# The end of full attention in a fused transformer kernel: the last batch's rows in four banks, scaling on VectorE, and GpSimd's first scatters between the steps

## What was changed

For the last batch alone, the four tiles take four PSUM banks in turn instead of one, each tile has its own buffer and statistics columns, and the transposed rows have three buffers instead of two. `f_turn` is split into `f_load`, `f_bias` and `f_turn`, so the last batch's input rows are loaded and get their bias in the last attention period. For the last batch VectorE applies g and b itself in two fused operations, and GpSimd only computes the reciprocal root. The 24 scatters of the first lot leave slot 29 and stand between these steps in `last_rows`: 3, 6, 1, 1 and 1 of them between the steps, 12 after the last `f_norm`. Batch 6's `h_turn`, `h_score` and `h_back` move into the same list.

```diff
-    if 1 <= b <= NB:
-        more.update({FT[t]: [("f_turn", b - 1, t)] for t in range(NT)})
+    if 1 <= b < NB:
+        more.update({FT[t]: [("f_load", b - 1, t), ("f_bias", b - 1, t), ("f_turn", b - 1, t)] for t in range(NT)})
...
+    if b == NB - 1:
+        for t in range(NT):
+            more[FO[t] + 1].append(("f_load", b, t))
+        more.setdefault(24, []).append(("f_bias", b, 0))
+        more.setdefault(26, []).append(("f_bias", b, 1))
...
-        out[29] += [("h_scatter", n) for n in range(*HLOT[0])]
     if b == NB:
-        for j, x in enumerate(("h_turn", "h_score", "h_back")):
-            out[10 + j].append((x, NB - 2))
+        del out[4:]
+        out[2].append(("h_turn", NB - 2))
+        out.append(last_rows(iter([("h_scatter", n) for n in range(*HLOT[0])])))
     return [x for part in out for x in part]
+
+
+def last_rows(lots):
+
+
+    b = NB - 1
+    some = lambda n: [next(lots) for _ in range(n)]
+    out = [("f_turn", b, t) for t in range(NT)] + [("f_bias", b, 2)] + some(3) + [("f_bias", b, 3)] + some(6)
+    out += [("h_score", b - 1), ("f_out", b, 0)] + some(1)
+    out += [("f_out", b, 1), ("f_norm", b, 0), ("h_back", b - 1)] + some(1)
+    out += [("f_out", b, 2), ("f_norm", b, 1)] + some(1) + [("f_out", b, 3), ("f_norm", b, 2), ("f_norm", b, 3)]
+    return out + list(lots)
...
-    k.moT = Ring([sb(f"m_oT{i}", [P, 2, P]) for i in range(2)])
-    k.zb = Ring([sb(f"m_z{i}", [P, D]) for i in range(4)])
+    k.moT = Ring([sb(f"m_oT{i}", [P, 2, P]) for i in range(3)])
+    k.zb = [Ring([sb(f"m_z{t}", [P, D])]) for t in range(NT)]
...
+    k.qF = Ring([Cell(k.ps[:, 4, :], done), Cell(k.ps[:, 5, :], done), Cell(k.ps[:, 7, :], at("m_of", NB - 1, G4 - 1)), k.qM.cells[0]])
...
+def rows_ring(k, b):
+
+    return k.qM if b < NB - 1 else k.qF
...
+            if b == NB - 1:
+                dv.scalar_tensor_tensor(z.ap[:, :], z.ap[:, :], n["mv"][:, 0, 0:1], k.mg1[:, :], ALU.subtract, ALU.mult).then_inc(*did("m_xn", b, t))
+                w.wait_ge(at("lnm_rs", b, t), at("m_xn", b, t))
+                dv.scalar_tensor_tensor(k.x2b[b][:, t, :], z.ap[:, :], n["rs"][:, 0:1], k.mb1[:, :], ALU.mult, ALU.add).then_inc(*did("m_lv", b, t))
+                continue
...
-        elif step == "f_norm":
+        elif step == "f_norm" and key[0] < NB - 1:
```

More of the change, by code:

```diff
@@ L1643, in setup_three @@
     k.qE, k.qO = Ring([k.ps[:, 4:6, :]]), Ring([k.ps[:, 7, :]])
+    done = [at("m_exp", NB - 1, G4 - 1, NT - 1, j) for j in range(2)]
+    k.qF = Ring([Cell(k.ps[:, 4, :], done), Cell(k.ps[:, 5, :], done), Cell(k.ps[:, 7, :], at("m_of", NB - 1, G4 - 1)), k.qM.cells[0]])
     four = 4 * S * 4
@@ L1651, in setup_three, with tile_norm @@
                Arena(nc, k.base, k.end2), k.early["end"]]
+def tile_norm(k, t):
+    n = k.lnm[0]
+    return dict(st=n["st"][:, t:t + 1, :], mv=n["mv"][:, t:t + 1, :], ve=n["ve"][:, t:t + 1], rs=n["rs"][:, t:t + 1])
 def band(ap, j):
@@ L1678, in sync_three @@
             sp.dma_start(k.yd[b * NT:(b + 1) * NT].rearrange("t p d -> p t d"), cols(k.mx)).then_inc(*did("d_myd", b))
-        elif step == "f_turn":
+        elif step == "f_load":
             b, t = key
-            z = k.zb.of((b, t))
+            z = k.zb[t].of((b, t))
             w.wait_ge(z.room, at("d_myd", b))
@@ L1686, in sync_three @@
             w.wait_ge(at("m_lb", b, t))
-            sp.dma_start(k.x2d[b * NT + t], k.zb.of((b, t)).ap[:, :]).then_inc(*did(f"d_x2_{t}", b, t))
+            sp.dma_start(k.x2d[b * NT + t], k.zb[t].of((b, t)).ap[:, :]).then_inc(*did(f"d_x2_{t}", b, t))
         elif step == "g_w1":
@@ L1770, in tensor_three @@
             b, t = key
-            m, ot = k.qM.take(("fT", b, t), at("m_oT", b, t)), k.ots.of(b)
+            m, ot = rows_ring(k, b).take(("fT", b, t), at("m_oT", b, t)), k.ots.of(b)
             w.wait_ge(at("m_on", b, 3), m.room)
@@ L1777, in tensor_three @@
             b, t = key
-            m, q = k.qM.take(("fo", b, t), at("m_zs", b, t)), k.moT.of((b, t))
+            m, q = rows_ring(k, b).take(("fo", b, t), at("m_zs", b, t)), k.moT.of((b, t))
             w.wait_ge(at("m_oT", b, t), m.room)
@@ L1832, in vector_three @@
             b, t = key
-            z, n = k.zb.of((b, t)), k.lnm[0]
+            z, n = k.zb[t].of((b, t)), tile_norm(k, t)
             w.wait_ge(at("m_wo", b, t), at("m_zb", b, t))
-            dv.tensor_tensor(z.ap[:, :], k.qM.of(("fo", b, t)).ap[:, 0:D], z.ap[:, :], ALU.add).then_inc(*did("m_zs", b, t))
+            dv.tensor_tensor(z.ap[:, :], rows_ring(k, b).of(("fo", b, t)).ap[:, 0:D], z.ap[:, :], ALU.add).then_inc(*did("m_zs", b, t))
             w.wait_ge(at("m_zs", b, t))
-            if (b, t) != (0, 0):
-                w.wait_ge(at("m_xn", *((b, t - 1) if t else (b - 1, NT - 1))))
+            if b:
+                w.wait_ge(at("m_xn", b - 1, t))
             ln_stats(k, dv, w, "lnm", key, n, [z.ap[:, :]])
@@ L1880, in scalar_three @@
             w.wait_ge(at("m_oTt", b, t), q.room)
-            ac.activation(q.ap[:, :, :], k.qM.of(("fT", b, t)).ap[:, 0:D].rearrange("p (c k) -> p c k", c=2), ACT.Copy).then_inc(*did("m_oT", b, t))
+            ac.activation(q.ap[:, :, :], rows_ring(k, b).of(("fT", b, t)).ap[:, 0:D].rearrange("p (c k) -> p c k", c=2), ACT.Copy).then_inc(*did("m_oT", b, t))
 def gpsimd_three(k, po, w, order):
@@ L1895, in gpsimd_three @@
                 po.indirect_dma_start(y.ap[:, :], None, k.yed, bass.IndirectOffsetOnAxis(ap=k.epos[:, n:n + 1], axis=0)).then_inc(*did(f"i_mg{y.i}", b, t, u))
-        elif step == "f_turn":
+        elif step == "f_load":
             b, t = key
-            z = k.zb.take((b, t), at(f"d_x2_{t}", b, t) if b < NB - 2 else at("m_lb", b, t))
+            k.zb[t].take((b, t), at(f"d_x2_{t}", b, t) if b < NB - 2 else at("m_lb", b, t) if b < NB - 1 else None)
+        elif step == "f_bias":
+            b, t = key
+            z = k.zb[t].of((b, t))
             w.wait_ge(at(f"d_mz{t}", b, t))
@@ L1902, in gpsimd_three @@
             b, t = key
-            z, n = k.zb.of((b, t)), k.lnm[0]
+            n = tile_norm(k, t)
             w.wait_ge(at("lnm_ve", b, t))
             po.tensor_tensor(n["rs"][:, 0:1], n["ve"][:, 0:1], k.mhalf[:, 0:1], ALU.pow).then_inc(*did("lnm_rs", b, t))
-        elif step == "f_norm":
+        elif step == "f_norm" and key[0] < NB - 1:
             b, t = key
-            z = k.zb.of((b, t))
+            z = k.zb[t].of((b, t))
             w.wait_ge(at("m_xn", b, t))
@@ L2041, in tensor_four @@
                 m = k.hA.take(("turn", b, c), at("h_xT", b, c))
-                w.wait_ge(at(f"d_hx2{b}", 0) if b < NB - 2 else at("m_lb", b, NT - 1), m.room)
+                w.wait_ge(at(f"d_hx2{b}", 0) if b < NB - 2 else at("m_lb" if b < NB - 1 else "m_lv", b, NT - 1), m.room)
                 for t in range(NT):
```

## The computation

```python
def _L0_ffn_ref(x, ...):                      # 8 batches, 512 rows, 256 columns
    attn_out = _mha(x, in_proj_w, in_proj_b, out_proj_w, out_proj_b)   # 16 heads of 16
    x = _layernorm(x + attn_out, ln1_g, ln1_b)       # (x - mean) * rsqrt(var + eps) * g + b
    moe_out = _hier_moe(x, ...)               # each row goes to one of 8 experts
    x = _layernorm(x + moe_out, ln2_g, ln2_b)
    return x
```

## Where the time went without the edit

| what | before |
|---|---|
| time, median of 3 runs (lowest to highest) | 2632.51 us (2616.74 to 2637.79) |
| the profiled execution: time, span of its core | 2632.67 us, 2630.4 us |
| mean granted TensorE clock, share of full speed | 0.918 |
| busy: PE, PEld | 2182.7 us (83%), 1161.7 us (44%) |
| busy: DVE, ACT, POOL | 1478.6 us (56%), 1180.4 us (45%), 1013.6 us (39%) |
| chain that ended last: PE, DVE, POOL, ACT, issue | 61%, 12%, 10%, 8%, 4% |

### Its profile

One profiled execution on the slowest core, in us unless ns is written; L12 is line 12 of the kernel. 1 busy time (PEld: TensorE's weight loads), 2 busy tenths in 40 slices (PEclk: granted clock), 3 DMA queues, 4 the chain that ended last, 5 costly groups with the idle time before them and its releaser, 6 DMA issues.

```text
span 2630.4 us, 33491 instructions
## 1 busy us (share of the span) xinstructions
PE 2182.7 (83%) x11656; PEld 1161.7 (44%) x11656; DVE 1478.6 (56%) x3123; ACT 1180.4 (45%) x2748; POOL 1013.6 (39%) x790
## 2 busy tenths in 40 slices
PE   2999898989898999855766967999999989945995
PEld 1555555545455555531335843333333322313774
DVE  1446767676768575846524436666676663313336
ACT  0776666666666666621112430455555544411221
POOL 0105657473737374832735522112221011153216
PEclk9999999999999999977888987999999998857998
DMA  7012222122100000020244532111111502014214
GB/s 228 10 41 68 77 73 78 66 69 86 53 22 5 14 5 13 5 83 5 84 134 138 164 91 72 29 43 41 53 43 49 178 17 69 5 52 134 65 54 132
DMA packets 149647, 173.97 MB, mean 66 GB/s; under 512 B 18633, under 2 KB 132809, under 8 KB 149226
## 3 DMA queue, kind: packets, MB, share of 16 engines
q1 hardware_dynamic: 79722, 78.17, 9.5%
q10 hardware_dynamic: 55216, 53.93, 6.1%
q0 software_dynamic: 14544, 39.73, 4.9%
HBM read 86.98 MB, written 80.61 MB: 64 GB/s over the span
## 4 chain that ended last, share of the span: by engine, by line
PE 61%; DVE 12%; POOL 10%; ACT 8%; issue 4%; ACTq 2%; DMA 2%; SPq 0%; POOLq 0%; DVEq 0%
PE ps L1748 11%; POOL prod L793 6%; ACT m_pt L1876 6%; PE ps L513 4%; PE ps L527 4%; PE ps L538 3%; PE ps L552 3%; DVE pb L676 3%; PE ps L1759 3%; PE ps L562 3%; PE ps L2092 3%; PE ps L2100 3%; DVE sc L805 3%; PE ps L1714 2%; PE ps L1186 2%
## 5 line engine op out<-in xcount | busy, mean ns | idle before, releaser
L1813 DVE TENSOR_REDUCE m_mx<-ps 128x2 f32<-128x1024 f32 x256 | 312.4, 1224 | 182.5 <-PE ps L1732 181.5
L1876 ACT ACTIVATE m_pt<-ps 128x1024 f32<-128x1024 f32 x256 | 262.0, 1023 | 320.5 <-PE ps L1748 320.5
L676 DVE CUSTOM_DVE_ANT_0 pb<-ps,bias,snl 128x128 f32<-128x128 f32 (+3 forms) x512 | 260.6, 547 | 254.1 <-PE ps L527 250.8
L793 POOL TENSOR_TENSOR prod<-qs,kvs 128x1024 f32<-128x1024 f32 x120 | 284.8, 2401 | 228.7 <-issue 132.2
L1748 PE MATMUL ps<-m_q,m_k 32*128 32x512 f32 x1024 | 302.1, 667 | 51.3 <-ACT m_pt L1876 43.5
L793 POOL TENSOR_TENSOR prod<-sc,kvs 128x1024 f32<-128x1024 f32 x120 | 279.2, 2355 | 110.7 <-ACT sc L909 101.1
L871 ACT ACTIVATE pb<-pb,mst 128x129 f32<-128x129 f32 (+3 forms) x512 | 283.5, 559 | 69.7 <-DVE mst L676 67.6
L1732 PE MATMUL ps<-m_k,m_q 32*128 32x512 f32 x1024 | 292.5, 672 | 5.2 <-DVE m_mx L1813 5.2
L882 ACT ACTIVATE ptb<-ps 128x512 f32<-128x512 f32 (+2 forms) x384 | 181.4, 491 | 147.6 <-PE ps L538 144.6
L538 PE MATMUL ps<-ident,pb 128*128 128x128 f32 x1280 | 188.2, 284 | 53.2 <-ACT rsb L858 52.4
L538 PEld LDWEIGHTS ps<-ident,pb 128*128 128x128 f32 x1280 | 142.9, 144 | 115.3 <-ACT rsb L858 57.6
(11 more groups left out here) (325 smaller groups left out, 3788.0 us busy)
## 6 DMA issues: line engine op xcount, KB each, us to landing
xe_scratch<-zt ACTq DMA_DIRECT2D x32, 1024.0 KB, 4.5
ye_scratch<-e_ys SPq DMA_DIRECT2D x36, 256.0 KB, 2.1
hw_w<-in_w SPq DMA_DIRECT2D x16, 512.0 KB, 6.0
ys_scratch<-h_ys SPq DMA_DIRECT2D x39, 128.0 KB, 1.7
xin<-in_x SPq DMA_DIRECT2D x8, 512.0 KB, 3.6
bias<-in_fside ACTq DMA_DIRECT2D x8, 512.0 KB, 11.7
xr<-in_x SPq DMA_DIRECT2D x32, 128.0 KB, 2.3
y_scratch<-e_y SPq DMA_DIRECT2D x8, 512.0 KB, 3.0
```

What stands on the lines that cost most here:

```text
L676: dv.tensor_tensor_reduce(pb.ap[:, j, SEG[t]:SEG[t] + n], rS.of(("S", b, p, t, j)).ap[:, 0:n], k.bias[:, h, CAUSAL[t]:CAUSAL[t + 1]], -1.0 ...
L793: e.tensor_tensor(out, one, two, ALU.mult).then_inc(*k.c.did(*product_done(step, b, t, u)))
L1813: dv.tensor_reduce(x.ap[:, t, 64 * half:64 * half + 64].rearrange("p (i r) -> p i r", i=2)[:, :, 16], k.qS.of((b, g, t, half)).ap, AX, ALU ...
L1876: ac.activation(p.ap[:, 2 * half:2 * half + 2, :], k.qE.of((b, g, kt, half)).ap, ACT.Exp).then_inc(*did("m_exp", b, g, kt, half))
```

## Forecast, written ahead of the run

Between attention and experts a chain of dependent steps, not any engine's work, was taken as the bound. 24.8 us, 5 to 6.5 for banks and about 1 for scaling made about 31 off 2632.5: 2602 us, range 2588 to 2614.

## On the chip

New time over old: 0.9867, so faster.

| | before | changed |
|---|---|---|
| time, median (lowest to highest) | 2632.2 us (2616.74 to 2637.79, 4 runs) | 2598.94 us (2595.33 to 2603.43, 4 runs) |
| ratio of the times | | 0.9867, 95% interval 0.9834 to 0.9901 |
| span of the profiled execution | 2630.4 us | 2601.4 us |
| mean granted TensorE clock | 0.918 | 0.928 |
| busy: PE, DVE, ACT, POOL | 2182.7, 1478.6, 1180.4, 1013.6 us | 2174.3, 1480.5, 1180.8, 1008.8 us |

A forecast was written before the change was run, and what follows sets the result against it.

The forecast's parts named there:

- VectorE's one wait behind the scatters: End of attention: VectorE waits 28.23 us for GpSimd's reciprocal root behind 24 scatters; batch 7's last rows and batch 6's scores queue.
- 24.8 us for that: TensorE's idle time from 2311.2 to 2336.0 before batch 6's transpose; with the scatters moved, 24.8 us come back.
- the 31 that the prediction added up: Batch 7's transpose, at 2362.1 before, was to start near 2331, about 31 us earlier.
- 5 to 6.5 us for four banks: Last batch's tiles follow at the projection's pace, some 1.7 us less for each of three or four tiles.
- About 1 us for VectorE's scaling: Last batch: VectorE applying the scaling saves about 1 us after the last tile.
- The sum of these two: Last batch's rows: 5 to 6.5 us for four banks plus about 1 us for VectorE's scaling.
- the remaining twelve scatters just fit behind the last rows: After the last rows: twelve scatters at 1.35 us, 16.2 us, fit into 17.05 us before the second lot's first scatter.
- The rival: Scatters delay roots, banks give nothing, about eight scatters stick out 11 us: about 14 us gained, 2618 us; within 1% 0.21.

## Afterwards

### Why the prediction was right, and where its terms were off

The main cause of the gain is the place of GpSimd's 24 scatters. With them alone moved, the kernel took 2607.51 us against 2634.89 for the kernel before, run beside it: 27.4 us less (ratio 0.9907, 0.9875 to 0.994). With everything else of the change and the scatters in their old place it took 2629.38 us, 5.5 us less (0.9974, 0.9958 to 0.999). The two add up to the whole change, 33 us (0.9867). On the traces, from GpSimd's last reciprocal root ahead of the scatters (batch 6's third tile; below, "the root") to the last batch's transpose, the shares are 31.3 and 7.1 us of 38.7. The traces' figure is larger than the times'; single executions reach the root up to 11 us apart, and 38.7 lies within the interval of the ratio (26 to 44 us).

- **That VectorE's one wait behind the scatters holds up everything: right.** 28.23 us of waiting for a single column of reciprocal roots, that of batch 6's fourth tile, kept the last attention rows, batch 6's scores and so the whole last batch back. With the scatters elsewhere the longest such wait was 3.3 us, and with them put back into the changed kernel it was 33.17 us.
- **24.8 us for that, read off TensorE's idle time: right for an attention that ends where it ended before; that it would end there was assumed without being said, and was wrong.** The idle time starts at the end of attention. Counted from the last result copy of attention, the scatters moved alone brought the last batch's transpose 23.8 us forward (from 52.2 to 28.4 us behind that copy). But attention itself ended earlier. In the kernel before TensorE was granted half its clock (0.50 to 0.53) through about the last 30 us of attention, in both profiles, and the last copy came 11.4 us after the root; with the scatters moved alone it came 4.0 us after it, and from the first to the last copy attention took 625.6 us against 634.1 and 633.0. So counted from the root the scatters moved alone gave 31.3 us, 7.4 more. The late end had cost nothing while the scatters were awaited: with all but the scatters changed, attention ended as early, and TensorE only stood idle longer, 33.5 us. No term of the prediction had these 7 us. The whole change, too, gave 31.3 us counted from the last copy, which is the 31 that the prediction added up, and 38.7 from the root; the times cannot tell the two apart.
- **5 to 6.5 us for four banks: wrong mechanism.** With one bank again the changed kernel's transpose came 0.4 us later. The term priced the projections' rhythm (3.75 us a tile against the 2.09 of a projection), but that rhythm no longer set the end: the projections finished, and the roots came later, behind scatters. With the first nine scatters left out, the transpose came 4.4 us earlier. The reading was too large as well. In the kernel before the fourth projection followed the third, at 2353.40, after only 2.59 us, so that the three steps from the first projection (2345.90) left 3.8 us to gain, not 5 to 6.5:

```profile
2345.90 2.07 PE L1781 MATMUL ps<-mw_wo,m_oT 128*128 128x256 f32 x4 [0.47 <-ACT m_oT L1881]
...
2355.99 2.08 PE L1781 MATMUL ps<-mw_wo,m_oT 128*128 128x256 f32 x4 [0.52 <-DVE m_z L1835]
```

- **About 1 us for VectorE's scaling, counted for the last tile: too small.** Given back to GpSimd, the scaling cost 5.1 us, nearly all of the four tiles' 1.44 us each, because GpSimd is the engine that paces the last rows, and work taken off it counts for every tile. The Trainium skill's page "GPSIMD Engine Reference", section "Key points", says VectorE is structurally about twice as fast on elementwise work. Here a step over 128x256 takes 0.72 us on GpSimd and 0.48 as VectorE's fused operation, which does two steps in one, a factor of 1.5; the gain came from whose queue the work left more than from that factor.
- **The sum of these two, 6 to 7.5 us for the rest of the change, against 7.1 measured on the traces: luck.** The bank term was too large and the scaling term too small by nearly the same amount. With the scatters already moved, the rest gave 7.4 us from the root; banks and scaling, if they simply add, make 5.5 of them; the last 1.9 us may belong to the early loads and biases, which no run changed by themselves.
- **That the remaining twelve scatters just fit behind the last rows: right.** They were said to take 16.2 us against 17.05 us until the second lot's places are known. They took 17.0 us, a pause of 2.10 us among them (2332.98 to 2349.93); GpSimd then waited 1.1 us for those places, and the scatters of the second lot began 17.6 us after the transpose.
- **The rival** that would have kept the gain within one per cent had three parts. That scatters between the steps hold the roots up came true at a small size: the first root of the last batch started 5.0 us after its input was ready, and leaving the first nine scatters out gave 4.4 us. That the overlap of the banks gives nothing came true, nearly (0.4 us). That some eight scatters stick out by 11 us behind the last rows did not, and that part held most of the 17 us that the rival would have cost.

Not settled: why the clock stays at half through the end of attention in the kernel before and in no other kernel profiled here. With the scatters alone moved it was back at full some 8 us ahead of the root, and so ahead of the first scatter; up to that point both kernels run the same steps in the same order, so the scatters' running cannot have made the difference. Two profiles against six do not exclude chance either.

### What to carry to other kernels

Look for the smallest result that a long list on another engine delays: one 0.57 us step queued behind 32 us of transfers to be issued cost more than the rest of this change brought. The idle time of the engine that suffers tells what comes back as long as the chain it starts from ends where it did (24.75 us read, 23.8 measured from the end of attention). The queue that sets the end of the wait tells how much there is at most: here the roots ahead of and behind the scatters stood 34.8 us apart, and 2.6 with the scatters moved alone. So read both, and ask what else would hold the engine up between them. Once the queue is split, find out which engine paces the stretch before pricing further savings: four banks instead of one gave 0.4 us here, while a step less on GpSimd counted for every tile.

### What the runs showed of the hardware

A scatter of 128 rows costs GpSimd 0.96 us and 0.30 us to the next one, and after the fourteenth of them comes a pause of 2.10 or 2.11 us, in the kernel before, in the changed one and in all the others; twenty-four in a row make 32 us. The longest single scatter took 1.26 us. TensorE's clock at the end of attention differs from kernel to kernel: between 2300 and 2310 us it was granted 0.52 and 0.50, half its speed, in the two profiles of the kernel before, and 1.00 with the scatters alone moved. TensorE was busy for 9.8 and 10.0 of those 10 us in the former and for 8.4 in the latter; the same four matmuls of a projection took 2.08 us at half clock and 1.13 at full.
